# Attention with the values of each block's first step run one step later, four probability buffers, and x tiles issued ahead of tables and weights

**Profiler page.** How to read it: one execution, slowest core, us unless ns; L and a number is a source line. 1 busy time by engine, 2 the same in 40 slices (tenths; PEclk the granted TensorE clock), 3 DMA queues, 4 the chain that set the end, 5 groups by cost and what they waited for, 6 DMA issues and landing times.

```text
span 2750.5 us, 54465 instructions; the slowest of 8 cores (2742.0 to 2750.5 us)
## 1 busy us (share of the span) xinstructions
PE 2404.3 (87%) x19527; PEld 1176.4 (43%) x19764; DVE 1461.3 (53%) x2797; ACT 1607.1 (58%) x1708; POOL 297.1 (11%) x375
## 2 busy tenths in 40 slices
PE   3899999999999999876777679999998888999998
PEld 2455555444444455543222234444443333444443
DVE  3555554355556533104666656665566665555552
ACT  3599999999999999994333322222223333444441
POOL 2010000000000000000000023333333330000000
PEclk9899999999999999998666689999999999999999
DMA  5211101023346400102332224444433334455441
GB/s 141 76 44 37 43 13 34 12 82 111 92 126 152 105 13 2 32 2 93 107 107 96 87 94 135 135 134 135 161 119 126 116 108 145 138 173 164 138 134 58
DMA packets 130072, 262.61 MB, mean 95 GB/s; under 512 B 41361, under 2 KB 74129, under 8 KB 129682
## 3 DMA queue, kind: packets, MB, share of 16 engines
q1 hardware_dynamic: 127362, 244.43, 27.8%
q0 software_dynamic: 2448, 14.68, 3.2%
HBM read 198.26 MB, written 75.50 MB: 100 GB/s over the span
## 4 chain that ended last, share of the span: by engine, by line
PE 70%; DVE 11%; ACT 9%; issue 7%; DMA 1%; DVEq 0%; ACTq 0%; SPq 0%; POOLq 0%; POOL 0%
PE p L798 16%; PE pwx L762 13%; PE acc L584 10%; PE sc L562 8%; PE pw L687 7%; ACT ptil L1368 6%; PE pf L510 5%; PE pcx L777 5%; PE pf L514 3%; ACT hsb L1474 2%; DVE atok L966 1%; DVE mincc L1219 1%; DVE bnbuf L1093 1%; PE pg L510 1%; DVE hsc L1206 1%
## 5 line engine op out<-in xcount | busy, mean ns | idle before, releaser
L1368 ACT ACTIVATE ptil<-sc,negM 128x1024 bf16<-128x1024 f32 x1024 | 1077.0, 1117 | 67.9 <-PE sc L564 62.0
L584 PE MATMUL acc<-vres,ptil 128*128 128x65 bf16 x8192 | 430.2, 195 | 36.9 <-DVE atok L966 36.0
L562 PE MATMUL sc<-qres,kres 64*128 64x512 bf16 x1024 | 394.1, 385 | 45.7 <-ACT ptil L1368 44.1
L584 PEld LDWEIGHTS acc<-vres,ptil 128*128 128x128 bf16 x8192 | 307.9, 98 | 273.3 <-issue 273.3
L564 PE MATMUL sc<-qres,kres 64*128 64x512 bf16 x1024 | 398.3, 389 | 0.0
L1474 ACT ACTIVATE hsb<-pcx,convb_s 128x512 bf16<-128x512 f32 x256 | 161.7, 685 | 380.1 <-PE pcx L777 370.1
L419 POOL TENSOR_SCALAR diag<-ident,convw_s 128x128 bf16<-128x128 bf16 x192 | 236.6, 1248 | 915.9 <-ACTq L232 471.2
L762 PE MATMUL pwx<-x,w1c 128*128 128x512 bf16 x1001 | 231.9, 381 | 41.0 <-DVE hsc L1206 39.8
L510 PE MATMUL pf<-x,wsb 128*128 128x512 bf16 x784 | 244.3, 381 | 11.8 <-DVE qres L1012 2.3
L1509 ACT ACTIVATE q<-m,posRM 128x1024 f16<-128x1024 f16 x128 | 141.1, 1142 | 175.9 <-DVE m L1300 175.7
L762 PE MATMUL pwx<-att,w1c 128*128 128x512 bf16 x1001 | 230.3, 380 | 2.5 <-issue 0.7
(11 more groups left out here) (177 smaller groups left out, 2500.2 us busy)
## 6 DMA issues: line engine op xcount, KB each, us to landing
xra<-w1t SPq DMA_DIRECT2D x64, 512.0 KB, 4.0
wst<-w2t SPq DMA_DIRECT2D x64, 512.0 KB, 4.3
hs_sp<-hsb SPq DMA_DIRECT2D x64, 512.0 KB, 3.3
xra<-x SPq DMA_DIRECT2D x32, 512.0 KB, 3.8
xrb<-x SPq DMA_DIRECT2D x32, 512.0 KB, 4.4
x_sp<-x2t SPq DMA_DIRECT2D x32, 512.0 KB, 2.9
w1c<-w1qt_sp SPq DMA_DIRECT2D x64, 256.0 KB, 4.5
att<-hs_sp SPq DMA_DIRECT2D x16, 1024.0 KB, 11.8
```

Of the source, the lines that this page charges most:

```text
L562: te.matmul(sc[:, 0:512], k.kres[0:64, kb:kb + 128], k.qres[0:64, qb:qb + 512], start=True, stop=True, tile_position=(0, 0))
L584: mm = te.matmul(k.acc[:, h * 512 + t * 65:h * 512 + (t + 1) * 65], P[:, h * 512 + t * 128:h * 512 + (t + 1) * 128], V[:, h * 65:(h + 1) * ...
L1368: a.activation(k.ptil[G % 3][:], k.sc[G % 2][:], AF.Exp, bias=k.negM[:, pi:pi + 1], scale=1.0).then_inc(q["ex"], 1)
```

**Timings so far.**

| what | value |
|---|---|
| time, median of 3 (lowest to highest) | 2751.89 us (2749.63 to 2911.49) |
| the profiled execution: own time, span of slowest core | 2752.02 us, 2750.5 us |
| spans of the eight cores | 2742.0 to 2750.5 us |
| busy over the span: TensorE, VectorE, ScalarE | 87%, 53%, 58% |
| start-up stage, up to the first scores (113.54 us) | 0 to 114 us |
| attention stage | 114 to 1255 us |
| in 116 to 1255 us (1139.00 us): TensorE busy, ScalarE busy | 1034.23 us, 1075.21 us |
| granted TensorE clock in 116 to 1255 us | 0.99 |

**Computes.**

```
x: (16, 2048, 1024) float32;  H = 1024, 16 heads of 64
h = layernorm(x)
q, k, v = h @ wq + bq, h @ wk, h @ wv + bv
q, k = rope(q, k, cos, sin)            # the last 1024 positions only
a = softmax(q @ k.T / 8) @ v           # per head, 2048 x 2048
x = x + layernorm(a @ wo + bo)
y = layernorm(x)                       # then an FFN with quantized weights and inputs:
y = conv1d(y @ w1q.T, taps 3) + conv_b # 1024 -> 4096, depthwise
y = quant(silu(y)) @ w2q.T             # 4096 -> 1024
out = x + layernorm(y)
```

**Patch.** Three things. In attention, the values of a block's first step (`kt == 0`) run in the second step, ahead of that step's own values; the first block alone keeps its order. The probability buffers become four. In start-up, the first four x tiles are issued before the small tables, the rotary tables after x tile 8; GpSimd issues the first two weight loads behind its work on tiles 0 and 3, where it issued both at its start; and VectorE casts the rotary tables behind its loop over tiles, where it did so within it.

```
 # declare
-    k.ptil = [sb(work, f"ptil{i}", [128, 1024], BF16) for i in range(3)]
+    k.ptil = [sb(work, f"ptil{i}", [128, 1024], BF16) for i in range(4)]
 # sync_program, loop over x tiles: the small tables, then the rotary tables
-        if t == 1:
+        if t == 3:
...
-        if t == 2:
+        if t == 8:
...
 # pool_program
-    load_qkv(g, k, 0)
-    load_qkv(g, k, 1)
     g.wait_ge(q["const"], 1)
     for t in range(NT128):
         pool_rstd(g, k, o, t)
+        if t in (0, 3):
+            load_qkv(g, k, t // 3)
 # tensor_attention
-        if kt == 0 and blk >= 1:
+        if kt == 1 and blk >= 1:
             te.wait_ge(q["norm"], blk)
-        V = ...
-        P = k.ptil[G % 3]
-        (8 matmuls into acc)
-        mm.then_inc(q["av_mm"], 1)
+            values(te, k, G - 1)
+        if kt > 0 or blk == 0:
+            values(te, k, G)
         if kt == 3 and blk >= 1:
             tensor_turn(te, k, blk - 1)
         tensor_fill(te, k, G)
+def values(te, k, G):
+    p, kt = G // NSTEP % RING, G % NKT
+    V = k.vres[:, (p * NKT + kt) * 130:(p * NKT + kt + 1) * 130]
+    P = k.ptil[G % 4]
+    for h in range(2):
+        for t in range(4):
+            mm = te.matmul(k.acc[:, h * 512 + t * 65:h * 512 + (t + 1) * 65],
+                           P[:, h * 512 + t * 128:h * 512 + (t + 1) * 128],
+                           V[:, h * 65:(h + 1) * 65],
+                           start=(kt == 0 and t == 0), stop=(kt == NKT - 1 and t == 3))
+    mm.then_inc(k.sem["av_mm"], 1)
 # vector_program, in and behind its loop over tiles
-        if t == 5:
+        if t == 4:
             vector_const2(v, k, o)
+    v.wait_ge(k.sem["trig_ld"], 64)
+    v.tensor_copy(k.cosfm[:], k.trig[0])
+    o.inc(v.tensor_copy(k.sinfm[:], k.trig[1]))
+    v.wait_ge(o.h, o.n)
 # vector_const2
-    v.wait_ge(q["trig_ld"], 64)
-    v.tensor_copy(k.cosfm[:], k.trig[0])
-    v.tensor_copy(k.sinfm[:], k.trig[1])
 # scalar_program, attention
-        if G >= 3:
-            a.wait_ge(q["av_mm"], G - 2)
-        a.activation(k.ptil[G % 3][:], k.sc[G % 2][:], AF.Exp, bias=k.negM[:, pi:pi + 1],
+        if G >= 4:
+            a.wait_ge(q["av_mm"], G - 3)
+        a.activation(k.ptil[G % 4][:], k.sc[G % 2][:], AF.Exp, bias=k.negM[:, pi:pi + 1],
```

More of the change, by code:

```diff
@@ L572, in tensor_attention @@
     for G in range(NSEQ * NG):
-        p = G // NSTEP % RING
         kt, blk = G % NKT, G // NKT
@@ L577, in tensor_attention @@
             scores(te, k, G + 2)
-        if kt == 0 and blk >= 1:
+        if kt == 1 and blk >= 1:
             te.wait_ge(q["norm"], blk)
-        V = k.vres[:, (p * NKT + kt) * 130:(p * NKT + kt + 1) * 130]
-        P = k.ptil[G % 3]
[L582 to L587, removed]
-        mm.then_inc(q["av_mm"], 1)
+            values(te, k, G - 1)
+        if kt > 0 or blk == 0:
+            values(te, k, G)
         if kt == 3 and blk >= 1:
```

**Estimate beforehand.** Start-up was taken as bound by loads, attention as nearly balanced, with ScalarE starved by late scores at block ends. The sum was 2752 - 12 (start-up) - 25 (attention) = 2715 us, range 2700 to 2736 us.

**Outcome.** The kernel now needs 1.5% less time.

The changed kernel takes 2710.65 us (median). Its ratio to the kernel before is 0.9847 (95% interval 0.9828 to 0.9866), which is 42 us of 2752 us. In some executions one half of the chip runs at a lower granted clock and the time is longer (2884.27 us in one of four of the kernel after), so all ratios, and the gains worked out from them, compare the other executions alone. The profiled execution took 2709.42 us, with a span of 2707.9 us on the slowest core (2700.7 to 2707.9 us).

A forecast was written before the change was run, and what follows sets the result against it.

The forecast's parts named there:

- both mechanisms: Start-up: tiles load first, so the first projection starts earlier; attention: scores no longer queue behind values waiting for VectorE's division.
- two terms: Gains of the two stages: start-up about 12 us net, attention 25 us.
- the discount: Attention: in blocks without projections ScalarE already hides TensorE's wait for the division, so 25 of the 36 us count.
- The doubled values: Attention, a block's second step: two sets of values add 0.42 us, less than the 0.57 us no longer waited.
- The step on start-up that failed: Start-up: six tiles and one weight block allow 30 to 34 us; first projection taken at 37 us, gaining 13 us.
- The second term: Start-up: the two table casts now stand on the chain between last tile and rope, costing 1.2 us.
- The way to a slower kernel: Doubled values make the next scores as late as before, weight blocks land some 10 us later: 2762 us; chance 0.01.

**Why the prediction was right, and which terms were mis-sized.**

The forecast was 2715 us, within a range of 2700 to 2736 us; 2710.65 us was measured. The direction and both mechanisms hold. Its two terms were off in opposite ways: attention 25 us forecast and 33 to 36 us measured, start-up 12 us forecast and 7 us measured. That the sum came within 5 us is in part luck, as the two misses cancel.

**The main cause** of the gain is the order of the values at a block's end. Before, the first values of a block waited 36.0 us in all (63 times 0.57 us) for VectorE's division, since both use the same accumulator, and the scores that ScalarE needs next were queued behind them on TensorE. Put off by a step, the values find the division done, and the wait is 1.0 us. With the new order and four buffers but the old start-up the kernel took 2720.02 us, 33 us less than before; with the new order and only three buffers it took 2721.68 us; with four buffers in the old order it took 2752.06 us, as before. So the order is the cause. The fourth buffer alone is worth nothing, and what it adds to the order, some 2 us by these times, is within their noise.

That one waiting set of matmuls holds up an independent one is told by the trace of the kernel before. At one block's end the values waited for the division and started at 415.57 us; the scores behind them started at 416.34 us, after these values and a projection, though the exponential that frees the scores' buffer had ended at 415.44 us. The Trainium skill states the rule in "TensorE: Matmul & The Clock Gate", section "The mechanism": matmuls start and end strictly in program order. By that rule, moving the waiting set in the program is the remedy, and the trace agrees: 36.0 us of wait became 1.0 us.

**The step on attention that failed** is the discount, the one term of the sum there that was mis-sized. The prediction took 25 of the 36 us, as it held that in blocks without projections ScalarE hides the wait already. Such blocks gain little indeed: they took 129.2 us before, and 128.1 us with the whole change or 128.9 us with its attention part alone. But they are only the last 8 of 64 blocks, an eighth, and the discount was almost a third. In the other 56 blocks the time from the third exponential to the fourth, where the late scores strike, fell from 1.65 to 1.02 us, more than the 0.57 us of TensorE's wait. That is a second part, which was not forecast at all: ScalarE's busy time for the same exponentials fell by 7.7 us. Busy time counts overlapped time once, and an exponential that follows at once starts before the one ahead has ended. Of the fourth exponentials of the 64 blocks, 1 did so before and 62 after. Idle time inside attention fell by 26.6 us (67.9 - 5.1 to 43.2 - 7.0 us, without the wait for the first scores), and 26.6 + 7.7 = 34.3 us is what the slowest core's stage lost.

**The doubled values** were weighed rightly: 0.42 us more work in a block's second step was said to cost less than the wait that goes. It costs about 4 us, in the times from the fourth exponential of a block to the fifth and from the sixth to the seventh, against a gain of 37 us from the third to the fourth.

**The step on start-up that failed** is the start of the first projection as one number, 37 us. It began at 33.3 to 34.2 us on four cores and at 38.9 to 40.5 us on the other four, and the late ones set the time: 49.8 us before and 40.5 us after on the latest, 9.3 us instead of 13. The sum counted six tiles and had them loaded at 30 to 34 us, with 3 us of layernorm behind. On three of the four late cores, the slowest among them, the chain waits for the seventh tile, which came at 35.6 to 36.7 us: VectorE takes its statistics ahead of the copy of the fifth tile, and TensorE's program order has the transposes that wait for that copy ahead of the first projection. Some 3.3 us follow, about what was allowed. On the fourth late core the sixth tile came at 34.7 us, and 5.8 us follow. The second term, 1.2 us for the two casts on the way to the first scores, was too small: from the last projection to the first exponential it takes 7.7 us on every core, where the latest cores took 5.7 us before. With the casts put back among the tiles it was 6.1 us, so the casts there cost 1.6 us; the rest, 0.4 us, is open. Together 9.3 - 2.0 = 7.3 us, as the first exponentials show. With the start-up part alone the kernel took 2744.62 us, 6.6 us less than before.

**The way to a slower kernel** that the prediction named, weights landing 10 us late and scores as late as ever, did not happen: the scores came in time, and the first projection started earlier on every core (33.3 to 40.5 us against 45.6 to 49.8 us before).

**What to carry to other kernels.**

Where an engine with a fixed program order must wait for another one at a block's end, move the waiting instructions behind independent work that a third engine needs; look first at what stands behind the wait in the queue, since this kernel's loss was the scores and not the values. Count the gain by the engine that was starved (time from start to start, step by step), and add the overlap that every stop costs it. For loads, judge a new order by the core that gets its data last, and place what leaves the loading stretch where its engine idles, not ahead of the stage's last chain.

**What the runs showed of the hardware that was not expected.**

An exponential that follows another at once costs less than its recorded duration. Uninterrupted runs, ScalarE's timeline of the kernel before, then after:

```profile
1179.05 41.53 ACT L1368 ACTIVATE ptil<-sc,negM 128x1024 bf16<-128x1024 f32 x41
```

```profile
1151.61 29.50 ACT L1376 ACTIVATE ptil<-sc,negM 128x1024 bf16<-128x1024 f32 x29 [0.25 <-PE sc L564]
```

Each is recorded at 1.11 us, yet 41 take 41.53 us: (41.53 - 1.11) / 40 = 1.01 us from start to start, an overlap of 0.10 us. A stop costs the idle time and this overlap. The Trainium skill's "ScalarE: Activation LUTs", section "What ACT_TABLE_LOAD costs", gives an overlap of about 93 ns for activations back to back; the trace agrees.

The load-bound start split the cores: in each two neighbours (0 and 1, 2 and 3, and so on) one core's first projection came 5 to 7 us ahead of the other's, at 33.9 and 39.9, 33.6 and 40.5, 33.3 and 38.9, 34.2 and 39.5 us. The data came unevenly too: from 10 to 40 us the four early cores moved 239 to 251 GB/s and the four late ones 219 to 223 GB/s, where before the change all eight moved 205 to 212 GB/s and the two of a pair stood 2 to 4 us apart (at most 2.2 us in the other kernels with the old start-up). With the start-up part alone it was again one of each two, but not always the same one. The Trainium skill's "HBM Reference", section "Specifications (TRN2)", says that the two cores of a pair share their memory's bandwidth; the split into pairs fits that, and no run here tested it. Why the new order moved more data in the same time, and why unevenly, is open.
